# Splitting the row maxima of an attention stage between ScalarE and VectorE, one step later

**Profile.** The page is one execution under the profiler, slowest core; times in us unless marked ns, Lnnn a source line. Parts: engine busy times, 40 slices in busy tenths (PEclk is TensorE's granted clock), DMA queues, the critical chain, the costliest instruction groups (busy, mean ns, idle before and its releaser), DMA issues. The chain is left out here.

```text
span 2122.0 us, 54414 instructions
## 1 busy us (share of the span) xinstructions
PE 1845.8 (87%) x17949; PEld 1383.3 (65%) x17949; DVE 1494.5 (70%) x4652; ACT 1267.0 (60%) x2469; POOL 1136.7 (54%) x1069
## 2 busy tenths in 40 slices
PE   4868888888888888888897479999999999999991
PEld 3656666666666666666664357777777777777760
DVE  4769999999999999999996345656565555554430
ACT  4657878878788888878887224444444444433330
POOL 4334555556464555556452346666676767654442
PEclk8879999999999999999998559999999999999995
DMA  4475665656565565656554248888888888899887
GB/s 153 145 207 173 185 187 176 187 182 202 159 198 179 176 186 168 189 189 202 159 155 124 84 139 203 189 215 191 210 193 211 191 211 188 201 200 184 183 145 197
DMA packets 362727, 382.72 MB, mean 180 GB/s; under 512 B 144532, under 2 KB 326096, under 8 KB 358288
## 3 DMA queue, kind: packets, MB, share of 16 engines
q1 hardware_dynamic: 320912, 338.66, 54.8%
q0 software_dynamic: 41664, 42.12, 12.0%
HBM read 232.83 MB, written 135.46 MB: 174 GB/s over the span
## 5 line engine op out<-in xcount | busy, mean ns | idle before, releaser
L1793 DVE SCALAR_TENSOR_TENSOR ml<-mid_bank,mh 128x512 bf16<-128x512 f32 x336 | 232.1, 691 | 330.6 <-ACT mh L1881 329.5
L1881 ACT ACTIVATE mh<-mid_bank 128x512 bf16<-128x512 f32 x336 | 200.6, 597 | 410.6 <-PE mid_bank L1572 410.6
L1060 ACT ACTIVATE probs<-t_bank 98x392 f32<-98x392 f32 x768 | 341.8, 502 | 141.5 <-PE t_bank L651 139.7
L859 DVE TENSOR_REDUCE row_max<-s_bank 98x2 f32<-98x392 f32 x768 | 395.2, 557 | 34.3 <-PE s_bank L635 32.7
L1947 POOL DMA_INDIRECT sums<-y_out,tail x168 | 265.1, 1578 | 158.5 <-DVE y_out L1823 111.0
L1589 PE MATMUL y_bank<-wst,ml 128*128 128x192 bf16 x1344 | 330.1, 246 | 0.0
L1586 PE MATMUL y_bank<-wst,mh 128*128 128x192 bf16 x1344 | 330.1, 246 | 0.0
L1588 PE MATMUL y_bank<-wst,mh 128*128 128x192 bf16 x1344 | 329.9, 245 | 0.0
L635 PE MATMUL s_bank<-k_stack,q_stack 96*98 96x196 f16 x1536 | 232.9, 258 | 82.8 <-DVE row_max L859 68.0
L651 PE MATMUL t_bank<-q_stack,k_stack 104*98 104x196 f16 x1536 | 220.1, 256 | 37.3 <-ACT probs L1060 34.9
L1228 POOL TENSOR_TENSOR x_lo<-x_buf,x_hi 128x588 f16<-128x588 f32 x128 | 166.4, 1312 | 157.8 <-DVE tilde L947 66.9
(11 more groups left out here) (236 smaller groups left out, 4518.2 us busy)
## 6 DMA issues: line engine op xcount, KB each, us to landing
wst<-packed SPq DMA_DIRECT2D x56, 1584.0 KB, 8.3
x_buf<-in_x_t SPq DMA_DIRECT2D x32, 1176.0 KB, 7.8
q_stack<-stack_parts SPq DMA_DIRECT2D x288, 98.0 KB, 2.5
k_stack<-stack_parts SPq DMA_DIRECT2D x288, 98.0 KB, 2.6
stack_parts<-qk_hi SPq DMA_DIRECT2D x32, 588.0 KB, 2.9
stack_parts<-qk_lo SPq DMA_DIRECT2D x32, 588.0 KB, 3.1
sums<-h_buf SPq DMA_DIRECT2D x32, 294.0 KB
h_in<-sums SPq DMA_DIRECT2D x32, 294.0 KB
```

Of the source, the lines that this page charges most:

```text
L859: nc.vector.reduce_max(row_max[st.odd][:, :, hh:hh + 1], s_bank[hh % 2][0:HALF, :, 0:TOKENS], AX.X).then_inc(max_ready, 1)
L1060: nc.scalar.activation(probs[st.odd][:, hh], t_bank[hh % 2][0:HALF, :, 0:TOKENS], ACT.Exp).then_inc(probs_ready, 1)
L1793: nc.vector.scalar_tensor_tensor(ml[n % MID][:], mid_bank[n % MID_PS][:], 0.0, mh[n % MID][:], ALU.max, ALU.subtract).then_inc(ml_ready, 1)
L1881: nc.scalar.activation(mh[n % MID][:], mid_bank[n % MID_PS][:], ACT.Relu).then_inc(mh_ready, 1)
```

**Timings so far.**

| what | us |
|---|---|
| time of the profiled execution | 2124.2 |
| its span | 2122.0 |
| busy in the stretch 60 to 1150 us (1090 us, attention): VectorE | 976.21 |
| the same, TensorE | 946.76 |
| the same, ScalarE | 876.48 |
| the same, GpSimd | 548.76 |
| TensorE waiting there for the exponentials of ScalarE | 32.2 |

**Task.**

```python
attn = jnp.einsum('bhnd,bhmd->bhnm', q, k) * D ** (-0.5)
neigh = lax.conv_general_dilated(attn.reshape(B * H, 1, N, N), kernel, ...)   # 3x3 ones, centre 0
attn = attn - BETA * neigh.reshape(B, H, N, N)
attn = jax.nn.softmax(attn - jnp.max(attn, axis=-1, keepdims=True), axis=-1)
out = jnp.einsum('bhnm,bhmd->bhnd', attn, v)
```

**Patch.** The high part of the maxima leaves VectorE for ScalarE, which makes it in the next step, behind its copy of the mixed values and ahead of its exponentials. VectorE makes the low part alone, in that next step too, behind its normalising and ahead of the maxima of heads 2 and 3. The arithmetic is the same. The transposition of the parts stays where it is, at the end of that step.

```diff
-            def split_maxima(st):
+            def low_maxima(st):
                 if st.there:
-                    dve.wait_ge(max_ready, HG * (st.s + 1))
-                    wait(dve, max_tr_ready, st.s - 1)
+                    dve.wait_ge(max_hi_ready, st.s + 1)
                     parts = max_parts[st.odd][:, :, PARTS:STACK].rearrange("p u (h r) -> p u h r", h=HG)
-                    nc.vector.tensor_scalar(parts[:, :, :, 0], row_max[st.odd][:], 1.0 / MAX_SCALE, None, ALU.mult
-                                            ).then_inc(max_hi_ready, 1)
-                    dve.wait_ge(max_hi_ready, st.s + 1)
                     nc.vector.scalar_tensor_tensor(parts[:, :, :, 1], row_max[st.odd][:], 1.0 / MAX_SCALE,
                                                    parts[:, :, :, 0], ALU.mult, ALU.subtract
                                                    ).then_inc(max_parts_ready, 1)
...
                 row_maxima(Step(body, kk, LOOK), (0, 1))
                 normalise(Step(body, kk, -2))
+                low_maxima(Step(body, kk, 1))
...
                 row_maxima(Step(body, kk, LOOK), (2, 3))
-                split_maxima(Step(body, kk, LOOK))
...
+            def high_maxima(st):
+                if st.there:
+                    act.wait_ge(max_ready, HG * (st.s + 1))
+                    wait(act, max_tr_ready, st.s - 1)
+                    parts = max_parts[st.odd][:, :, PARTS:STACK].rearrange("p u (h r) -> p u h r", h=HG)
+                    nc.scalar.mul(parts[:, :, :, 0], row_max[st.odd][:], 1.0 / MAX_SCALE).then_inc(max_hi_ready, 1)
...
                 copy_mixed(Step(body, kk, -1))
+                high_maxima(Step(body, kk, 1))
                 exponentials(Step(body, kk, 0), (0, 1))
```

**Forecast.** VectorE was taken as the attention stretch's busiest engine, delaying TensorE. About 60 us gained, against about 50 us for new hold-ups and waits and 19 us on ScalarE, made it 9 us slower: 2149 us, between 2105 and 2188.

**Outcome.** About level: a run takes 0.44% less time than it did.

The changed kernel took 2126.22 us (median of 12 runs, 2121.78 to 2133.76) against 2136.65 us before (12 runs, 2127.96 to 2141.75): a ratio of 0.9956, 95% interval 0.994 to 0.9972. It is faster by about 10 us. The forecast was 2149 us, slower; the time lies inside the range that was given, and on the other side.

A forecast was written before the change was run, and what follows sets the result against it.

The forecast's parts named there:

- charge of about 50 us: Attention stretch: new GpSimd hold-ups of VectorE's moved low part plus its waits for ScalarE, about 50 us lost.
- What bounds the stage: Attention stretch: VectorE is the busiest engine, and its late maxima cost TensorE 67.5 us of idle time.
- The gain of 60 us: VectorE's path without the high part: 30 us plain work, 30 us hold-up (about 0.9 us in one step over 32 pairs).
- Hold-ups move more than they vanish: Low part, ahead of the maxima of heads 2 and 3: GpSimd now holds it there, delaying maxima that ran beside GpSimd.
- The new hold-up foreseen in the first step of a pair: Low part after normalising: GpSimd holds it about 0.9 us; the same expected in one or two more of six steps.
- VectorE waits for ScalarE for 0.4 us in several steps: Low part must wait for ScalarE's copy and high part: VectorE loses some 0.4 us in several steps.
- ScalarE without slack, 19 us: ScalarE gets 192 operations, about 38 us, ahead of its exponentials; without slack in half the steps, so about 19 us.

**Why the prediction was wrong.**

The main cause of the 10 us is that the high part's operation left VectorE, worth 39 us, of which ScalarE's side (its time and VectorE's wait for it) took back 27. The step that failed is the prediction's charge of about 50 us, on top of the gain, for new hold-ups by GpSimd and waits for ScalarE: the hold-ups came to 92 us before and 88 after, so only the wait was new, and it cost 19.4 us. Five kernels, each one edit from the next, give the sum in medians:

| step | us | difference |
|---|---|---|
| kernel before | 2136.65 | |
| both parts on VectorE, but in the new place | 2138.06 | +1.4 (not clear of the noise) |
| the high part's operation left out | 2099.36 | -38.7 |
| ScalarE makes it, VectorE doesn't wait for it | 2106.8 | +7.4 |
| VectorE waits for it: the changed kernel | 2126.22 | +19.4 |

The medians of the kernel before lie from 2133.88 to 2136.65 us in three sets of runs, so each step is uncertain by a few us: by the ratios the four are +3, -39, +10 and +16 us, by the starts of the last row maxima +0.9, -36.4, +9.0 and +17.7.

- **What bounds the stage: right.** It named VectorE the busiest engine there, with TensorE waiting for its row maxima. That wait fell from 67.5 to 42.7 us, and putting the high operation back on VectorE in its old place, its result unused, added 60.2 us of busy time and 66 us. It doesn't hold without end: with the low part replaced by a reduction over zeros, 59 us of busy time went and the time fell by 16 us.
- **The gain of 60 us (30 us of plain work and 30 us of hold-ups by GpSimd): too large.** In this chain it was 38.7 us. In the new place the high operation, 89.6 us busy with its hold-ups, took only 43.0 us with it when it was left out: the low part behind it went from 36.4 to 83.0 us. So the plain work of about 33 us (192 operations of 0.173 us) goes, and of the hold-ups only a little. The price depends on what stands beside the operation: by the 66 us of its old place the gain would have been about right, and the charges 56 us in place of the 69 forecast. In either account the charges were too high.
- **Hold-ups move more than they vanish: right, but entered as a cost of its own.** Above their shortest times the high and the low part were held up for about 60 + 32 = 92 us before. After the change it was 60 us in the low part and 28 us in the low tilde part, the operation that follows the last maxima in one step of six and that had not been held up before: 88 us. The new hold-up foreseen in the first step of a pair, 0.9 us in each of 32, is there with 31 us in all. But the prediction took as gone only 30 us of old hold-ups, those of one step in six, and charged all new ones and the wait for ScalarE at about 50 us; as many old ones went as came, so only the wait should have been charged. This is the largest error of the sum. Moving both operations to the new place, hold-ups and all, changed the time by a ratio of 1.0014 (0.9995 to 1.0033).
- **VectorE waits for ScalarE for 0.4 us in several steps: right in kind.** It waited 36.4 us in all, 64 times, and making it wait cost 19.4 us.
- **ScalarE without slack, 19 us: too large.** Its operation took 0.217 us, as estimated (0.2), but its 41.6 us cost 7.4 us. ScalarE had room: its idle time ahead of the exponentials fell from 140 to 110 us.
- **In one sum:** forecast 60 - 50 - 19, 9 us slower; measured 38.7 - 19.4 - 7.4 - 1.4, 10.5 us faster.

Hold-ups do cost time here. With the low part replaced by a maximum over zeros, a reduction that took at most 168 ns in all 192 steps, the kernel took 2110.02 us, 16 us less than the changed one, though VectorE's wait for ScalarE rose to 52.1 us. "SBUF — State Buffer" of the Trainium skill, in "Who interferes with whom", says that a VectorE instruction with two SBUF inputs contends with a GpSimd instruction that reads SBUF, and that a reduction never does on this chip. The two sets of durations, up to 1762 ns for the low part and at most 168 for the reduction, agree.

What isn't shown: how the 19.4 us of waiting divide. VectorE's idle time for it lies in four steps of a pair's six, the most, 17 us of 36, in the fourth. From the kernel without the wait to the changed one the low part's busy time also rose from 77.5 to 90.1 us, 9 us of it in that fourth step, where it meets GpSimd by being late; VectorE's wait for TensorE's scores fell meanwhile from 70.7 to 50.9 us. Nor is it shown what TensorE's clock has in the differences: in this stretch its mean was 0.94 with both parts on VectorE in the new place, 0.96 with the high part left out and 0.95 in the two kernels after that, and no run holds it fixed.

**What to carry to other kernels.**

Where a group's mean is far above its shortest duration (487 against 173 ns for the high part here), it is a wait that the profile counts as work; moving or removing the operation hands much of it to the next operation of a form that can be held up, so count old and new hold-ups in one account, and look for a form that isn't held up. An operation handed to another engine costs the wait for its result before it costs that engine's time: here 19.4 against 7.4 us. To price the two sides of a move, leave each out in turn.

**What was not expected of the hardware.**

One more ScalarE instruction in each of the steps came with 47 us more, 43.3 us of it waiting for nothing that the profile shows, twice in each of eleven passes of the loop, and with nearly twice the bytes on an instruction queue (0.53 to 1.00 MB). These numbers suggest that the loop's code is then loaded again in each pass; no run tested it. Whoever doubles an instruction to price it should read the waits for issue before the time.
